# Normalising the last batch of an attention kernel on chip instead of through DRAM

**Profiler page.** The page is one execution under the profiler, slowest core; times in us unless marked ns, Lnnn a source line. Parts: engine busy times, 40 slices in busy tenths (PEclk is TensorE's granted clock), DMA queues, the critical chain, the costliest instruction groups (busy, mean ns, idle before and its releaser), DMA issues.

```text
span 884.1 us, 15028 instructions
## 1 busy us (share of the span) xinstructions
PE 788.1 (89%) x5126; PEld 253.2 (29%) x5126; DVE 742.5 (84%) x1300; ACT 689.8 (78%) x1366; POOL 491.8 (56%) x490
## 2 busy tenths in 40 slices
PE   3797779799999999999999999999999999999972
PEld 1332112223332323323233332323232233323320
DVE  6797999698989898999998989899899898998601
ACT  2884667588888888888888888888888888888880
POOL 7832003646686747566667675748675756444250
PEclk9897989899999999999999999999999999999996
DMA  9981722632837374645537282817364543831231
GB/s 246 263 199 40 191 94 89 169 47 64 173 62 175 60 170 69 160 68 141 95 111 125 61 171 35 203 31 184 67 158 68 148 86 65 168 73 22 35 44 53
DMA packets 94414, 99.08 MB, mean 112 GB/s; under 512 B 16437, under 2 KB 82998, under 8 KB 91190
## 3 DMA queue, kind: packets, MB, share of 16 engines
q1 hardware_dynamic: 75154, 85.80, 39.1%
q0 software_dynamic: 19184, 12.33, 11.3%
HBM read 54.05 MB, written 47.19 MB: 114 GB/s over the span
## 4 chain that ended last, share of the span: by engine, by line
PE 67%; DVE 20%; ACT 8%; issue 3%; DMA 2%; SPq 0%; ACTq 0%; DVEq 0%
PE psum L578 22%; PE psum L549 17%; DVE mx L880 13%; PE psum L512 7%; PE psum L566 7%; ACT probsT L796 4%; PE psum L650 4%; DVE xT L946 2%; PE psum L586 2%; PE psum L530 2%; PE psum L491 2%; ACT xT L779 2%; ACT oT L749 1%; PE psum L480 1%; DVE xt L950 1%
## 5 line engine op out<-in xcount | busy, mean ns | idle before, releaser
L880 DVE TENSOR_REDUCE mx<-psum 128x1 f32<-128x512 f32 x1024 | 646.1, 682 | 70.7 <-PE psum L549 63.0
L796 ACT ACTIVATE probsT<-psum 128x512 f32<-128x512 f32 x1024 | 569.8, 601 | 145.7 <-PE psum L566 141.1
L549 PE MATMUL psum<-k_stack,q_stack 48*128 48x512 bf16 x1024 | 329.2, 389 | 29.3 <-DVE mx L880 22.1
L566 PE MATMUL psum<-q_stack,k_stack 50*128 50x512 bf16 x1024 | 324.1, 388 | 9.5 <-DVE late L828 3.7
L578 PE MATMUL psum<-probsT,v_ones 128*32 128x512 f32 x2048 | 276.3, 611 | 10.5 <-ACT oT L749 6.6
L549 PEld LDWEIGHTS psum<-k_stack,q_stack 48*128 48x128 bf16 x1024 | 69.9, 94 | 353.2 <-DVE mx L880 322.8
L1093 POOL DMA_INDIRECT lg<-xn_rows,idx_all x64 | 63.4, 990 | 89.8 <-DVE w_all L931 72.8
L1110 POOL DMA_INDIRECT out_dram<-xt,idx_all x64 | 101.1, 1579 | 19.5 <-issue 14.3
L566 PEld LDWEIGHTS psum<-q_stack,k_stack 50*128 50x128 bf16 x1024 | 66.7, 94 | 25.5 <-ACT probsT L796 17.1
L578 PEld LDWEIGHTS psum<-probsT,v_ones 128*32 128x32 f32 x2048 | 41.8, 108 | 97.6 <-issue 53.9
L512 PE MATMUL psum<-e_split,w_split 128*128 128x512 f32 x192 | 62.7, 435 | 7.7 <-issue 5.7
(11 more groups left out here) (113 smaller groups left out, 613.0 us busy)
## 6 DMA issues: line engine op xcount, KB each, us to landing
stack_dram<-split SPq DMA_DIRECT2D x32, 384.0 KB
q_stack<-stack_dram SPq DMA_DIRECT2D x30, 384.0 KB, 6.6
k_stack<-stack_dram SPq DMA_DIRECT2D x30, 384.0 KB, 8.4
stack_dram<-split SPq DMA_DIRECT2D x32, 256.0 KB
o_dram<-oT SPq DMA_DIRECT2D x256, 18.0 KB
stack_dram<-split SPq DMA_DIRECT2D x32, 128.0 KB
out_dram<-in_L_attn_x_dram SPq DMA_DIRECT2D x16, 256.0 KB, 3.5
w<-in_L_ffn_w_dram SPq DMA_DIRECT2D x32, 128.0 KB
```

Source lines behind the costliest of these rows:

```text
L549: nc.tensor.matmul(psum[:, SM[n % 3], :], q_stack[rows, b % SLOTS, a, m * P:(m + 1) * P], k_stack[rows, b % SLOTS, a, :], start=True, stop ...
L566: nc.tensor.matmul(psum[:, ST[m % 3], :], k_stack[rows, b % SLOTS, a, i * P:(i + 1) * P], q_stack[rows, b % SLOTS, a, :], start=True, stop ...
L796: nc.scalar.activation(probsT[:, 4 * (step % 3) + j, :], psum[:, ST[m % 3], :], ACT.Exp, scale=SCALE).then_inc(exp_done, 1)
L880: nc.vector.tensor_reduce(mx[:, chunk % 2, at:at + 1], psum[:, SM[n % 3], :], AX_X, ALU.max).then_inc(max_done, 1)
```

**Old kernel.**

- median of three runs: 887.7 us
- profiled execution: 885.73 us
- its span: 884.1 us
- busy PE / DVE / ACT / POOL: 788.1 / 742.5 / 689.8 / 491.8 us
- mean granted TensorE clock: 0.969
- share of the chain that ended last: PE, DVE, ACT, issue, DMA: 67%, 20%, 8%, 3%, 2%
- stretch 860 to 884 us: PE, DVE, ACT busy: 6.29, 2.63, 3.74 us
- the same stretch: mean granted TensorE clock: 0.64

**Computes.**

```python
xn = layernorm(x)                              # x: (16, 512, 128) f32
qkv = (xn @ Wqkv + bqkv).reshape(B, L, 3, 16, 8)
q, k = apply_rope(q, k)                        # 16 heads of 8
scores = einsum('bhqd,bhkd->bhqk', q, k) / sqrt(8)
out = einsum('bhqk,bhkd->bhqd', softmax(scores), v)
attn = out.reshape(B, L, 128) @ Wout + bout
result = x + attn + ffn(xn)                    # ffn: router, top 32 of 256 tokens for each expert, 16 experts
```

**Patch.** For the last batch the stores of `oT`, the load of the denominators, the store and spread of their inverses and the multiplication over the whole batch are gone. Each group is transposed from `oT` to rows (tokens on partitions), where a head's denominator lies beside its numerators; VectorE inverts and multiplies, and writes the four groups into `row_norm`, ordered as the projection wants them. Groups 0 to 2 do this in the loop, as new tasks "n" at steps 246, 250 and 254; group 3 after it. Then `row_norm` is transposed back in two banks, copied to `onorm` by ScalarE (left half) and VectorE (right half), and projected; the sum and the store are made in two halves. Expert tasks have one free step less, and move slightly.

```diff
+    for g in range(3):
+        at[LAST - 10 + 4 * g] = ("n", g)
...
+TASK_NO["n", 3] = len(TASK_NO)
...
+        row_norm = rest[:, 0].rearrange("p (t d r a) -> p t d r a", t=T, d=HD, r=2)
+        LAST_BANKS = (MISC, PV)
...
-                    store_oT(b, b % 2, 0)
+                    if b < B - 1:
+                        store_oT(b, b % 2, 0)
...
-                elif at == 10:
+                elif at == 10 and b < B - 1:
                     store_oT(b, b % 2, 1)
-                elif at == 14:
+                elif at == 14 and b < B - 1:
                     store_oT(b, b % 2, 2)
...
             sp.dma_start(att_sum, out_rows[last_rows, :].rearrange("(t p) d -> p t d", p=P)).then_inc(base_in, DMA)
-            store_oT(B - 1, 1, 3)
-            load_den(B - 1, 1)
-            store_rden(B - 1, 1)
-            spread_rden(B - 1, 1)
-            sp.wait_ge(last_made, 1)
-            sp.dma_start(out_rows[last_rows, :].rearrange("(t p) d -> p t d", p=P), att).then_inc(last_out, DMA)
-            sp.wait_ge(last_out, DMA)
+            for half in range(2):
+                sp.wait_ge(last_made, half + 1)
+                sp.dma_start(out_rows[(B - 1) * S + 2 * half * P:(B - 1) * S + 2 * (half + 1) * P, :]
+                             .rearrange("(t p) d -> p t d", p=P), att[:, 2 * half:2 * half + 2, :]).then_inc(last_out, DMA)
+            sp.wait_ge(last_out, 2 * DMA)
...
+            def turn_group(no, g):
+                pe.wait_ge(oT_made, 4 * (B - 1) + g + 1)
+                start_task(no)
+                for t in range(T):
+                    last = nc.tensor.transpose(misc[:, t * P:(t + 1) * P], oT[:, g % 2, t * P:(t + 1) * P], ident)
+                last.then_inc(misc_done, 1)
+
+            def turn_back():
+                pe.wait_ge(row_made, 2)
+                pe.wait_ge(max_done, 64 * B)
+                for t in range(T):
+                    nc.tensor.transpose(psum[:, SM[t // 2], (t % 2) * P:(t % 2 + 1) * P], rest[:, 0, t * P:(t + 1) * P],
+                                        ident).then_inc(norm_turned, 1)
+
+            def project_last():
+                for t in range(T):
+                    pe.wait_ge((norm_left, norm_right)[t // 2], 1)
+                    nc.tensor.matmul(psum[:, LAST_BANKS[t // 2], (t % 2) * P:(t % 2 + 1) * P],
+                                     onorm[:, t * P:(t + 1) * P], wo[:], start=True, stop=True).then_inc(misc_done, 1)
...
-            project_out(LAST_TASK, B - 1)
+            turn_group(TASK_NO["n", 3], 3)
+            turn_back()
+            project_last()
...
-                after(act, oT_out[g % 2], G * DMA * (2 * b + g // 2))
+                if b == B - 1 and g >= 2:
+                    act.wait_ge(misc_done, TASK_NO["n", g - 2] + 1)
+                else:
+                    after(act, oT_out[g % 2], G * DMA * (2 * b + g // 2))
...
             save_oT(B - 1, 3)
+            act.wait_ge(norm_turned, 2)
+            nc.scalar.copy(onorm[:, 0:2 * P], psum[:, SM[0], 0:2 * P]).then_inc(norm_left, 1)
...
+            def normalise_group(no, g):
+                if g == 0:
+                    dve.wait_ge(rden_out, DMA * (B - 1))
+                    dve.wait_ge(split_step, SPLIT_STEPS * B)
+                dve.wait_ge(misc_done, no + 1)
+                of_row = misc.rearrange("p (t a r c) -> p t a r c", t=T, a=2, r=2)
+                inverse = rden[:, 0:4 * T].rearrange("p (t a r) -> p t a r", t=T, a=2)
+                nc.vector.reciprocal(rden[:, 0:4 * T], misc.rearrange("p (n c) -> p n c", c=32)[:, :, HD]
+                                     ).then_inc(row_den, 1)
+                dve.wait_ge(row_den, g + 1)
+                for a in range(2):
+                    last = nc.vector.tensor_tensor(
+                        row_norm[:, :, :, :, 2 * g + a].rearrange("p t d r -> p t r d"), of_row[:, :, a, :, 0:HD],
+                        inverse[:, :, a].rearrange("p t (r c) -> p t r c", c=1).broadcast_to([P, T, 2, HD]), ALU.mult)
+                    if g == 3:
+                        last.then_inc(row_made, 1)
+                if g < 3:
+                    last.then_inc(misc_free, 1)
...
             dve.wait_ge(base_in, DMA)
             nc.vector.tensor_tensor(att_sum, att_sum, bout_bv[:].rearrange("p (a d) -> p a d", a=1)
                                     .broadcast_to([P, T, D]), ALU.add).then_inc(base_made, 1)
-            invert_den(B - 1)
-            dve.wait_ge(num_in, DMA * B)
-            dve.wait_ge(rden_in, DMA * B)
-            nc.vector.tensor_tensor(onorm, num, rden_all, ALU.mult).then_inc(norm_made, 1)
+            normalise_group(TASK_NO["n", 3], 3)
+            dve.wait_ge(norm_turned, 4)
+            nc.vector.tensor_copy(onorm[:, 2 * P:4 * P], psum[:, SM[1], 0:2 * P]).then_inc(norm_right, 1)
             dve.wait_ge(base_made, 1)
-            dve.wait_ge(misc_done, LAST_TASK + 1)
-            nc.vector.tensor_tensor(att, misc.rearrange("p (t d) -> p t d", t=T), att_sum, ALU.add).then_inc(last_made, 1)
+            for half in range(2):
+                dve.wait_ge(misc_done, LAST_TASK + 2 * half + 2)
+                nc.vector.tensor_tensor(att[:, 2 * half:2 * half + 2, :],
+                                        psum[:, LAST_BANKS[half], 0:2 * P].rearrange("p (t d) -> p t d", t=2),
+                                        att_sum[:, 2 * half:2 * half + 2, :], ALU.add).then_inc(last_made, 1)
```

More of the change, by code:

```diff
@@ L65, in schedule @@
         at[free[n * len(free) // len(experts)]] = task
-    assert len(at) == 4 * NB - 6 + 2 * NB + 5 + len(experts)
+    assert len(at) == 4 * NB - 6 + 2 * NB + 8 + len(experts)
     return at
@@ L260, in attention_and_experts @@
         norm_made = sem("norm_made")
+        row_den = sem("row_den")
+        row_made = sem("row_made")
+        norm_turned = sem("norm_turned")
+        norm_left = sem("norm_left")
+        norm_right = sem("norm_right")
         misc_done = sem("misc_done")
@@ L622, in task @@
                     project_out(no, b)
+                elif name == "n":
+                    turn_group(no, b)
                 elif name == "l":
@@ L939, in task @@
                 no = TASK_NO[name, b]
-                if name == "c":
+                if name == "n":
+                    normalise_group(no, b)
+                elif name == "c":
                     low_part(no, b)
```

**Estimate beforehand.** Exponentials and value products alternating up to 865 us, then 12.8 us of mostly DRAM round trips, bound the kernel. 9.8 + 1.5 - 0.5, about 11 us off 887.7, gave 876.7 us, range 874.0 to 880.0.

**Effect.** Change in run time: -1.2%.

The kernel after takes 877.15 us (median of four runs, 876.38 to 877.45). The kernel before took 887.02 us beside it (four runs, 883.77 to 891.39). The ratio is 0.9884, with a 95% interval of 0.9853 to 0.9915, that is 7.5 to 13 us less.

What follows compares the result with a forecast made beforehand.

Steps and rivals of the forecast that it cites:

- The main cause: After the last sums' copy: 12.8 us, nearly all DRAM round trips, before the projection, set the kernel's end.
- The on-chip replacement: Last copy to projection, last group: transposes, short VectorE operations and copies take 3.0 us instead of 12.8, 9.8 less.
- three short VectorE operations: In the last group's path to the projection: a reciprocal and two small products, 0.8 us of the 3.0.
- all four transposes back: In the last group's path, between the products and the copy to the projection: 0.7 us of the 3.0.
- hand-offs: Between the operations from the last copy to the projection: 0.4 us of the 3.0.
- The projection and the addition: At the end: projection 1.16 us instead of 2.09, second half overlapping the first half's addition; 1.5 us less.
- The store: After the last addition: it remains, two halves landing hardly earlier than one; no gain counted.
- The turns in the loop: Three groups turned inside the loop, some 0.7 us of TensorE each, partly hidden behind exponentials: 0.5 us cost in all.
- The residual load: Ready in time: its VectorE addition starts about 2.5 us before VectorE must invert the last group.
- The way to no gain: Turns delay batch 14's projection and residual load, last group 7 us late; near 888 us; within 0.5% 0.03, slower 0.02.

**Why the prediction was right in its sum, and where a step missed.**

**The main cause, as forecast: the DRAM round trips at the end set it.** Before, the last batch's sums went through a store, a load of the denominators, a store of their inverses and a 4.21 us spread, and the projection began 12.82 us after the last copy of the sums. With these trips left out of the old kernel (and with them the last inversion, 0.56 us, so that the last batch is not divided rightly), it took 873.69 us against 885.71, and the tail, from the end of the last copy to the end of the span, fell from 18.59 to 6.31 us; 12.04 of these 12.28 us lie between the copy and the last product. With one small trip put back into the new kernel the tail rose again by 3.74 us, from 6.72 to 10.46.

**The on-chip replacement: 3.0 us forecast, 2.38 measured.** This is the time from the last copy to the projection. Four transposes took 0.67 us, as those of the expert inputs in the loop had. I counted 0.8 us for three short VectorE operations; they took 0.68 on the chain of waits (0.27 and 0.41). I counted all four transposes back, 0.7 us, before the copy, but the copy on ScalarE starts after two, 0.45 us. Of the 0.4 for hand-offs 0.2 came. So this step gave 10.44 us instead of 9.8.

**The projection and the addition: this step failed in its size.** I expected 1.5 us less: the projection at the 1.16 us that it takes in the loop instead of 2.09, because TensorE is never idle for long, and half of the addition hidden behind it. It gave 0.81. Two things were wrong. The sum was too large: the projection accounts for 0.93 us (2.09 less 1.16), and the half addition that is left takes 0.42 of a whole one's 0.69, so 1.2 us was the most to be had. And the projection took 1.61 us, 0.44 more than the 1.17 that it took in the new kernel with its last sum and store whole. Behind the loop TensorE ran two sets of four transposes, idle for 0.71 and 0.78 us ahead of them and for 0.24 ahead of the projection, and within the projection its granted clock fell from 1.00 to 0.50, from 2.4 to 1.2 GHz. The Trainium skill, "TensorE: Matmul & The Clock Gate", section "Part 1: The HAM clock gate", puts it that the clock is gated to half or full rate by how busy the array has been recently; the trace shows these two levels, 1.00 up to 870.20 us and 0.50 from 871.20 on. Why it fell just there stays open: with the sum and store whole, and everything ahead of the projection alike, the clock held at 1.00.

**The store: none forecast, 0.62 us measured.** I held that two halves land hardly earlier than one store. The part behind the last addition fell from 2.90 to 2.28 us. It varies with one whole store: 2.71 us in the new kernel, 3.58 in the old one without the trips; with halves it was 2.25 to 2.28 in three kernels. The tail as a whole was 0.33 us shorter with halves than without, though the projection took 0.44 longer there.

**The turns in the loop: 0.5 us forecast, 0.30 measured, by another way than I reasoned.** The turns, the transposes of groups 0 to 2 in the loop, take 0.66 us of TensorE each. I expected part of that time to show. The second and the third cost nothing: their stretches, between the last three copies of the sums, took 10.79 and 6.82 us, against 10.78 and 6.82 before. The first took the step of a longer expert task, and its stretch became 0.34 us shorter (10.30 for 10.64). What I put at nothing is that this moves expert tasks: 58 of 112 stand one to five steps earlier. In the 660 us up to the first copy of batch 15 that cost 0.5 to 0.6 us, in all three kernels with turns in the loop and in none of the three without, though no turn lies there. On the way the same moves made the copies up to 1.6 us late and up to 0.3 early, so that the net is where this shift happens to stand at the end: the size came out near, by luck.

**The residual load: in time, as forecast.** I estimated that its addition on VectorE would start about 2.5 us before the reciprocal of the last group; it started 2.78 before it and was over by 866.53 us, 2.1 us ahead. The way to no gain that I named, the turns delaying batch 14's projection and with it this load, did not come about: that projection began 4.45 us after the start of group 1's copy in batch 15, against 4.44 before.

**The sum.** The tail gave 11.87 us, the loop took 0.30; that is 11.57 us for the change, where I forecast 11 (10.8 unrounded). The steps missed by 0.64, -0.69, 0.62 and 0.20 us, and that they partly cancel is luck. The profiled spans differ by 9.5 only, since the profiled run of before had reached batch 1 2.07 us earlier: -11.87 + 0.30 + 2.07 = -9.50. Two profiles of programs that are the same up to the tail were 2.87 us apart at that point. So the measured 9.9 us (887.02 to 877.15), with an interval of 7.5 to 13, agrees with 11.6, and such starts blur it; the old kernel alone took 887.02 us in one set of runs and 885.71 in another. That the time came within 0.5 us of the 876.7 forecast is therefore more than the working can claim. What varies in the first 177 us stays open: the granted clock from 20 to 40 us ranged from 0.60 to 0.91 over six profiles of programs alike up to there, and no run shows what sets it.

**What to carry to other kernels.**

A chain of small, dependent DRAM trips costs its whole length after a loop: in the old kernel the last batch's four transfers are 10.26 us of the chain of waits that ended last, and no such transfer of an earlier batch, whose trips run during the next batch, stands on it. So give the last iteration another way, even one that does more work on the engines. Do all of that work but the last group's inside the loop, where it cost 0.30 us in all; left to the end, the other three groups cost 4.99 us. A task put into a full schedule moves its neighbours, and these moves cost time of their own, here 0.5 to 0.6 us. And where starts vary by more than the terms to be read, as here by 2.87 us, compare two traces from a common late event on.

**What the runs showed of the hardware.**

- A store of 8 KB to DRAM took 1.40 us and the load of it 1.56, with the DMA engines 5% busy from 869.0 to 872.7 us. In the kernel before, the 32 KB store of the inverses took 2.44 us and the 32 KB load of the denominators 2.14. The Trainium skill, "DMA: Bandwidth & Descriptors", section "Latency and other measured facts", speaks of a fixed cost of about 2 us for a DMA, smaller when the memory is less loaded; the two small transfers stayed below 2 us.
- TensorE's clock fell though work kept coming to it. With all four groups turned behind the loop, a set of transposes every 1.50 us of which 0.63 us were busy, the granted clock went from 1.00 to 0.53 at the fourth group; four transposes then took 1.10 us instead of 0.64, and the projection 2.09 us. The same projection took 1.17 us where the granted clock was 1.00.
